# Attention 1 of a two-layer decoder: weights loaded in the stage before, first steps reordered, combined tokens in two buffers, weight splits one step later

### What is the reference?

```python
x = _layernorm(x + _L0_attn_ref(x, ...))            # self-attention, 16 heads
x = _layernorm(x + _L0_xattn_ref(x, ctx_2048, ...)) # cross-attention, 16 heads
x = _layernorm(x + _L0_ffn_ref(x, ...))             # "experts 0": 16 experts, top 2, and a shared one
x = _layernorm(x + _L1_attn_ref(x, ...))            # "attention 1"
x = _layernorm(x + _L1_xattn_ref(x, ctx_2048, ctx_2048, L1_xattn_decay))
x = _layernorm(x + _L1_ffn_ref(x, ...))             # "experts 1": 8 experts, top 2, and a shared one

def _L1_attn_ref(x, Wq, bq, Wk, bk, Wv, bv, Wo, bo):   # d = 4 heads of h = 64
    q, k, v = (to_heads(x @ W + b) ...)
    weights = softmax(einsum('bdsh,bdth->bdst', q, k) / 2)
    feats = einsum('bdst,bdth->bdsh', weights, v)
    return feats.reshape(B, S, F) @ Wo + bo

def _L1_xattn_ref(q, k, v, decay):                     # out = q * (running sum of k*v, with decay)

def _L1_ffn_ref(x, rms_weight, router_w, ...):
    h = rmsnorm(x) * rms_weight
    # softmax router, top 2 of 8, renormalised; silu(h @ gate) * (h @ up) @ down of each expert and of the shared one
```

### Which lines change?

- The loads of the four projection matrices, the biases, the selection matrix and the first two experts' weights are issued by SyncE during the first block of experts 0, into buffers that are allocated ahead of it. Before, they were issued as attention 1 began.
- In the first steps (those with no pair to prepare for experts 1) TensorE projects pair u + 1 ahead of the transposes of pair u + 2, and ScalarE copies those transposes after the projections.
- The combined tokens `y_c` have two buffers, so VectorE's weighting of a pair no longer waits for the norm of the pair before; GpSimd's root does instead.
- The weight splits run one step later: expert u + 1 in step u where it was u + 2, so the last one is done in the last step.
- GpSimd's memsets stand all behind the second fetch, where they stood ahead of the third and of the fourth.

```diff
--- before.py
+++ after.py
@@ -184,10 +184,42 @@
         idx = sb("idx", [P, 2, NB + 2], mybir.dt.int32)
         top = sb("top", [P, 4, NB])
         by_token = sb("by_token", [P, NB, 2, D])
+        ahead = LoadedAhead(ctx, nc, ins, sb)
         experts_0(nc, signals, ins, sb, need_alone, psum, x_res, ident, gate, rank_e, before, table, idx, top, by_token[:, :, 0],
-                  rows_out, by_token[:, :, 1])
+                  rows_out, by_token[:, :, 1], ahead)
         attention_experts_1(nc, signals, ins, out, sb, need_alone, psum, x_res, ident, identb, half, idx, top, by_token, rows_out,
-                            router, rms_w, rank_e[:, E0 - E1:])
+                            router, rms_w, rank_e[:, E0 - E1:], ahead)
+
+
+class LoadedAhead:
+
+
+    def __init__(self, ctx, nc, ins, sb):
+        self.ins = ins
+        self.w_all = sb("a2_w", [P, 4, KC, D])
+        self.b_qk = sb("a2_b_qk", [P, 2, KC])
+        self.b_v, self.b_o = sb("a2_b_v", [P, D]), sb("a2_b_o", [P, D])
+        self.w_in = sb("a2_w_in", [P, 2, 2, KC, P])
+        self.down_in = sb("a2_down_in", [P, 2, D])
+        self.select = sb("a2_select", [COMB0, TILES1 * P], BF16)
+        self.loaded, self.select_loaded = (ctx.enter_context(nc.semaphore("a2_" + n)) for n in ("loaded", "select_loaded"))
+        self.w_loaded = [Signal(ctx.enter_context(nc.semaphore(f"a2_w_loaded{s}")), 0, 3 * 16) for s in range(2)]
+
+    def fetch_expert(self, sp, t):
+        for n, name in enumerate(("l1m_gate", "l1m_up")):
+            sp.dma_start(self.w_in[:, t % 2, n], self.ins[name].rearrange("(c p) h -> p c h", p=P)[:, :, t * P:(t + 1) * P]) \
+                .then_inc(self.w_loaded[t % 2].sem, 16)
+        sp.dma_start(self.down_in[:, t % 2], self.ins["l1m_down"][t * P:(t + 1) * P]).then_inc(self.w_loaded[t % 2].sem, 16)
+
+    def fetch(self, sp):
+        for k, n in enumerate("qkvo"):
+            sp.dma_start(self.w_all[:, k], self.ins["l1_" + n].rearrange("(c p) n -> p c n", p=P)).then_inc(self.loaded, 16)
+        sp.dma_start(self.b_qk[:], self.ins["l1_bqk"]).then_inc(self.loaded, 16)
+        sp.dma_start(self.b_v[:], self.ins["l1_bv"].broadcast_to([P, D])).then_inc(self.loaded, 16)
+        sp.dma_start(self.b_o[:], self.ins["l1_bo"].broadcast_to([P, D])).then_inc(self.loaded, 16)
+        sp.dma_start(self.select[:], self.ins["select1"].bitcast(BF16)).then_inc(self.select_loaded, 16)
+        for t in range(2):
+            self.fetch_expert(sp, t)
 
 
 def self_attention_0(nc, signals, ins, sb_, need_alone, psum, x_res, ident, identb, half, w_qk, w_v, w_o,
...
@@ -1255,6 +1287,7 @@
                 sp.dma_start(w2_s[:], ins["l0m_sw2"].rearrange("(c p) d -> p c d", p=P)).then_inc(ws_loaded, 16)
                 sp.dma_start(w1[:], ins["l0m_w1"].rearrange("(c p) h -> p c h", p=P)).then_inc(w_loaded, 16)
                 sp.dma_start(w2[:], ins["l0m_w2"].rearrange("(c p) d -> p c d", p=P)).then_inc(w_loaded, 16)
+                ahead.fetch(sp)
                 sp.wait_ge(rows_zeroed, 16)
 
             @block.tensor
...
@@ -1791,18 +1820,9 @@
         with nc.Block() as block:
             @block.sync
             def _(sp):
-                for n in "qkvo":
-                    sp.dma_start(w[n], ins["l1_" + n].rearrange("(c p) n -> p c n", p=P)).then_inc(loaded, 16)
-                sp.dma_start(b_qk[:], ins["l1_bqk"]).then_inc(loaded, 16)
-                sp.dma_start(b_v[:], ins["l1_bv"].broadcast_to([P, D])).then_inc(loaded, 16)
-                sp.dma_start(b_o[:], ins["l1_bo"].broadcast_to([P, D])).then_inc(loaded, 16)
-                sp.dma_start(select[:], ins["select1"].bitcast(BF16)).then_inc(select_loaded, 16)
-                for t in range(TILES1):
+                for t in range(2, TILES1):
                     need(sp, w_split, t - 2, 2)
-                    for n, name in enumerate(("l1m_gate", "l1m_up")):
-                        sp.dma_start(w_in[:, t % 2, n], ins[name].rearrange("(c p) h -> p c h", p=P)[:, :, t * P:(t + 1) * P]) \
-                            .then_inc(w_loaded[t % 2].sem, 16)
-                    sp.dma_start(down_in[:, t % 2], ins["l1m_down"][t * P:(t + 1) * P]).then_inc(w_loaded[t % 2].sem, 16)
+                    ahead.fetch_expert(sp, t)
                 for g in range(NG):
                     for k in range(2):
                         need(sp, finished, g, 2 * k + 2)
@@ -1873,27 +1893,18 @@
                         if j % 2:
                             mm.then_inc(used.sem, 1)
 
-                def step(u):
-                    t, a, h = u + 2, u + 1, u - 2
-                    if 0 <= u <= LAST:
-                        need(pe, qk_copied, u, 6)
-                        for j in range(2):
-                            need(pe, att_copied, u - 1, j + 1)
-                            for k in range(H2):
-                                mm = pe.matmul(psum[:, S[j], k * P:(k + 1) * P], q_pad[:, k, j * P:(j + 1) * P],
-                                               kt[:, k // 2, j * P:(j + 1) * P], start=True, stop=True)
-                            mm.then_inc(scores.sem, 1)
-                    if 0 <= h:
-                        turn_h(h)
+                def turn(t):
                     if 0 <= t <= LAST:
                         need(pe, done["c"], t, 2)
                         need(pe, turn_copied, t - 1, 1)
-                        need(pe, ht_copied, h, 2)
+                        need(pe, ht_copied, t - 4, 2)
                         for kc in range(KC):
                             for j in range(2):
                                 mm = pe.transpose(psum[:, T, kc * PAIR + j * P:kc * PAIR + (j + 1) * P],
                                                   x_res[:, 2 * t + j, kc * P:(kc + 1) * P], ident[:])
                         mm.then_inc(turned.sem, 1)
+
+                def project(a):
                     if 0 <= a <= LAST:
                         if a == 0:
                             pe.wait_ge(loaded, 7 * 16)
@@ -1911,6 +1922,24 @@
                                 mm = pe.matmul(psum[:, V, j * D:(j + 1) * D], xt[:, a % 2, kc, j * P:(j + 1) * P],
                                                w["v"][:, kc], start=kc == 0, stop=kc == KC - 1)
                         mm.then_inc(v_done.sem, 1)
+
+                def step(u):
+                    t, a, h = u + 2, u + 1, u - 2
+                    if 0 <= u <= LAST:
+                        need(pe, qk_copied, u, 6)
+                        for j in range(2):
+                            need(pe, att_copied, u - 1, j + 1)
+                            for k in range(H2):
+                                mm = pe.matmul(psum[:, S[j], k * P:(k + 1) * P], q_pad[:, k, j * P:(j + 1) * P],
+                                               kt[:, k // 2, j * P:(j + 1) * P], start=True, stop=True)
+                            mm.then_inc(scores.sem, 1)
+                    if 0 <= h:
+                        turn_h(h)
+                    if 0 <= h:
+                        turn(t)
+                    project(a)
+                    if h < 0:
+                        turn(t)
                     if u == LAST:
                         need(pe, v_added, LAST, 1)
                         raise_(0, 0)
@@ -1993,14 +2022,18 @@
                     nc.scalar.copy(comb_t[:, n * HALF * P:(n + 1) * HALF * P], psum[0:COMB0, EXPAND[1 - n]].bitcast(BF16)) \
                         .then_inc(comb_copied, 1)
 
-                def step(u):
-                    t, a, h, c, g = u + 2, u + 1, u - 2, u + 2, u + 3
-                    if 0 <= h:
-                        copy_h(h)
+                def copy_x(t):
                     if 0 <= t <= LAST:
                         need(act, turned, t, 1)
                         need(act, v_done, t - 2, 1)
                         nc.scalar.copy(xt[:, t % 2].rearrange("p c t -> p (c t)"), psum[:, T]).then_inc(turn_copied.sem, 1)
+
+                def step(u):
+                    t, a, h, c, g = u + 2, u + 1, u - 2, u + 1, u + 3
+                    if 0 <= h:
+                        copy_h(h)
+                    if 0 <= h:
+                        copy_x(t)
                     if 0 <= u <= LAST:
                         for j in range(2):
                             need(act, max_taken, u, j + 1)
@@ -2045,7 +2080,7 @@
                     if 0 <= g <= LAST:
                         need(act, rooted["c"], g, 4)
                         for j in range(2):
-                            nc.scalar.activation(x_res[:, 2 * g + j], y_c[:, j], ACT.Identity, scale=rstd["c"][:, 0, j:j + 1],
+                            nc.scalar.activation(x_res[:, 2 * g + j], y_c[:, g % 2, j], ACT.Identity, scale=rstd["c"][:, 0, j:j + 1],
                                                  bias=shift_c[:, j:j + 1]).then_inc(done["c"].sem, 1)
                     if 0 <= c < TILES1:
                         need(act, w_loaded[c % 2], c // 2, 3 * 16)
@@ -2186,15 +2221,16 @@
                                 .then_inc(normed.sem, 1)
```

(39 more changed lines are left out.)

### What does the profiler show before the change?

How to read it: one execution, slowest core, us unless ns; L and a number is a source line. 1 busy time by engine, 2 the same in 40 slices (tenths; PEclk the granted TensorE clock), 3 DMA queues, 4 the chain that set the end, 5 groups by cost and what they waited for, 6 DMA issues and landing times. The chain is left out here.

```text
span 1050.5 us, 19209 instructions
## 1 busy us (share of the span) xinstructions
PE 830.6 (79%) x6562; PEld 568.6 (54%) x6563; DVE 623.2 (59%) x1315; ACT 440.1 (42%) x1004; POOL 416.0 (40%) x693
## 2 busy tenths in 40 slices
PE   3699989868878888876619599952877778999996
PEld 3466666523323333322206488842767666878885
DVE  6456776568787878886184111103676986555554
ACT  1133332317666666666313144422656644233221
POOL 4655443265656565633117300015667652010000
PEclk8699999959899888999759799985989898999999
DMA  3945733032222223210792333333211100000000
GB/s 103 217 81 114 189 71 63 28 94 75 68 74 77 72 68 84 63 49 2 253 366 106 105 120 120 120 120 103 71 36 56 31 1 1 1 21 1 21 22 20
DMA packets 90696, 86.27 MB, mean 82 GB/s; under 512 B 8713, under 2 KB 86497, under 8 KB 89905
## 3 DMA queue, kind: packets, MB, share of 16 engines
q1 hardware_dynamic: 87537, 76.77, 26.5%
q0 software_dynamic: 3072, 8.39, 2.5%
HBM read 39.98 MB, written 19.40 MB: 57 GB/s over the span
## 5 line engine op out<-in xcount | busy, mean ns | idle before, releaser
L1084 DVE TENSOR_REDUCE a_neg_max<-psum 128x2 f32<-128x512 f32 x256 | 165.8, 673 | 44.4 <-PE psum L973 43.5
L1036 ACT ACTIVATE stack<-psum 128x512 f32<-128x512 f32 x256 | 147.0, 596 | 67.5 <-PE psum L983 66.4
L973 PE MATMUL psum<-stack 64*128 64x256 bf16 x512 | 100.2, 294 | 22.1 <-DVE a_neg_max L1084 20.9
L1848 PE MATMUL psum<-by_token,a_w_parts 128*128 128x512 f32 x432 | 112.4, 409 | 0.0
L983 PE MATMUL psum<-stack 64*128 64x256 bf16 x512 | 99.3, 286 | 8.3 <-DMA stack<-a_max_rows 7.8
L1848 PEld LDWEIGHTS psum<-by_token,a_w_parts 128*128 128x128 f32 x432 | 82.5, 192 | 15.7
L947 PE MATMUL psum<-stack,a_v_pad 128*32 128x256 f32 x1024 | 86.4, 411 | 3.8 <-ACT a_max_rows L1011 1.7
L973 PEld LDWEIGHTS psum<-stack 64*128 64x128 bf16 x512 | 32.5, 98 | 98.2 <-DVE a_neg_max L1084 69.6
L578 DVE TENSOR_REDUCE neg_max<-psum 128x4 f32<-128x512 f32 x64 | 43.7, 685 | 50.2 <-PE psum L444 50.2
L1618 DVE COPY m_r_t<-psum 128x512 f32<-128x512 f32 x24 | 15.6, 686 | 86.0 <-PE psum L1529 86.0
L498 ACT ACTIVATE probs<-psum 128x512 f32<-128x512 f32 x64 | 38.6, 603 | 64.3 <-PE psum L423 64.3
(11 more groups left out here) (293 smaller groups left out, 1944.5 us busy)
## 6 DMA issues: line engine op xcount, KB each, us to landing
stack<-parts SPq DMA_DIRECT2D x48, 256.0 KB, 5.0
stack<-parts SPq DMA_DIRECT2D x96, 128.0 KB, 2.6
expert_rows<-m_zeros SPq DMA_DIRECT2D x1, 6144.0 KB, 25.7
m_r_tok<-expert_rows SPq DMA_DIRECT2D x12, 512.0 KB, 4.3
expert_results<-m_y_tok SPq DMA_DIRECT2D x12, 512.0 KB, 3.2
stack<-mask_scratch SPq DMA_DIRECT2D x32, 128.0 KB, 2.7
m_w<-in_l0m_w SPq DMA_DIRECT2D x1, 4096.0 KB, 22.5
m_w<-in_l0m_w SPq DMA_DIRECT2D x1, 2816.0 KB, 12.0
```

What stands on the lines that cost most here:

```text
L973: mm = pe.matmul(psum[:, B[n % 2], qc * T1:(qc + 1) * T1], head[:, 0, qc * P:(qc + 1) * P], head[:, 1], start=True, stop=True)
L1036: nc.scalar.activation(probs[:, (n ^ 1) % 8], psum[:, C[n % 2]], ACT.Exp).then_inc(exps.sem, 1)
L1084: nc.vector.tensor_reduce(neg_max[:, j, :, n % 2, n % 8 // 2], psum[:, B[n % 2]].rearrange("p (c t) -> p c t", t=T1), AX.X, ALU.max, negat ...
L1848: mm = pe.matmul(psum[:, (GATE, UP)[n][i % 2]].rearrange("p (b t) -> p b t", t=P), w_parts[:, wp, n, kc, t * P:(t + 1) * P], ht_parts[:, 4 ...
```

### How long did it take before?

| what | us |
| --- | --- |
| time before, median of 3 | 1058.52 (1056.98 to 1058.91) |
| time of the profiled execution | 1052.26 |
| its span | 1050.5 |
| PE busy over the span | 830.6 (79%) |
| DVE busy | 623.2 (59%) |
| ACT busy | 440.1 (42%) |
| POOL busy | 416.0 (40%) |

### Faster or slower?

Run time stayed within half a per cent, up by 0.46%.

| kernel | median us | executions | ratio to the kernel before |
| --- | --- | --- | --- |
| before | 1056.84 (1049.55 to 1061.63) | 22 | |
| changed | 1060.3 (1058.4 to 1064.5) | 22 | 1.0046, 95% interval 1.0029 to 1.0062 |

A forecast was written before the change was run, and what follows sets the result against it. No engine is full at attention 1's start and the handover; GpSimd's program order sets the pace. Gains of 1.5 + 0.8 + 5.1 = 7.4 us less 3.5 for the late split net about 4: 1054.5 us, range 1051 to 1058.

The forecast's parts named there:

- the sum: At the first softmax 1.5 + 0.8 + 5.1 = 7.4 us sooner; less 3.5 at the handover, net about 4 us.
- The head start of attention 1: First steps of attention 1, paced by GpSimd's program order: the first softmax comes 7.4 us sooner.
- 1.5 us at the first root: Start of attention 1: GpSimd still issues the second pair's gathers and clears buffers, so its first root comes only 1.5 us sooner.
- 0.8 us at the third fetch: GpSimd, start of attention 1: clearing no longer stands ahead of the third fetch, saving 0.8 us.
- 5.1 us before the fourth: GpSimd, second root to fourth fetch: first weight split and clearing of the combine buffer, 5.15 us, are gone from there.
- The first gathers: Front of attention 1: they land 7.33 us after the last was issued, beside weight loads; without those loads 3 to 4 us.
- The late split at the handover: Handover to experts 1: VectorE's first product waits for the last split on GpSimd, starting 3.5 us late; TensorE's next transposes wait too.
- the steps between would carry the head start on: Later steps of attention 1, alike in both orders, should carry on the 7.4 us gained at the first softmax.
- projecting ahead of the transposes: First steps of attention 1: like the second buffer for combined tokens, it shortens waits that end earlier anyway; no gain counted.
- The way to the other side: Pair steps, about 18 us each, absorb the head start while the late split still costs 3.5 us: then about 1062 us.

### Why was the prediction wrong?

I had forecast 1054.5 us, 4 us under the 1058.5 us then known of the kernel before. The kernel became about 4.9 us slower (1060.3 us; ratio 1.0046, 95% interval 1.0029 to 1.0062).

**The main cause: early loads that hold up the end of a block.** The step that failed: the sum had no term for the issue of the loads in experts 0. I counted what they took from attention 1 and treated their issue during experts 0 as free, since SyncE has little else to do there. But fourteen DMAs were added in front of the point where every engine waits for every other, the end of the first block of experts 0. In the changed kernel the first of them took SyncE 15.76 us to issue, until 547.58, behind the two expert weight matrices of 2816 and 4096 KB that it had issued just before; the thirteen behind it took 8.5 us more, and the last was out at 556.14. SyncE had been free for 16.4 us there and now needed 24.4: by these figures, as an estimate, the hold alone would have cost about half a us, and the fourteen issues without it (8.45 us on a queue that does not hold) nothing. Routing on VectorE had ended at 547.02. The second block began at 556.59, and the part from the first routing operation to there took 31.17 us where it had taken 22.08. With the fourteen loads moved into the second block, where SyncE waits for the scatter anyway, the part took 22.10 us and the kernel 1052.09 us, 8.2 us under the changed one and 0.43% under the kernel before (ratio 0.9957, 0.994 to 0.9974). The bytes were the same, so it is the issue ahead of the block's end, not the traffic, that costs the time.

The Trainium skill, "Perfetto Trace Analysis", section "DMA Instruction — HWDGE (DVE, Sync)", says that the time which a profile reports for such an instruction runs until its descriptors are generated and its issuer is free again, and that the transfers may begin before that, where more descriptors are made than the descriptor buffer holds. My reading, that a load which finds the buffer full holds its issuer, fits the traces: 15.76 us for the load right behind the two matrices, 0.37 us for the same load 17 us later. How full the buffer was is seen in none of them.

**The head start of attention 1: right, and its size too.** I had said that GpSimd's program order sets the pace there, and that the first softmax would come 7.4 us sooner; it was 7.88. The terms: 1.5 us at the first root, measured 1.69; 0.8 us at the third fetch, measured 0.68 (2.62 us from the first root to it before, 1.94 after); 5.1 us before the fourth, measured 5.11. The first gathers came early too, with 2.90 us from the last of them to VectorE's first product (3 to 4 expected, 7.48 before), but GpSimd was still at its next gathers and clearings. That kept the loads' share small: with the loads back in attention 1 and all else of the change kept, the start took 35.01 us against 33.60, so loading ahead is worth 1.4 us there. That kernel took 1054.0 us, not to be told from before (ratio 0.9992, 0.9969 to 1.0015).

**The late split at the handover: right, 3.3 us for 3.5.** The last weight split stands in the last step of the pair pipeline, VectorE's first product of experts 1 waits for it, and the gap ahead of that product grew from 2.23 to 5.49 us. With the early loads in the second block, the last split one step earlier brought the gap back to 2.23 us and the kernel from 1052.09 to 1049.56 us.

**That the steps between would carry the head start on: wrong by 3.1 us.** I had said that projecting ahead of the transposes only shortens waits that end earlier anyway, and that the later steps carry the head start on. In step 0 the projections of the next pair are now done before the transposes, so TensorE runs out of work while ScalarE is at the softmax of pair 0: it was busy 1.31 of the 4 us from 746, where it had been busy all 4. The granted clock then fell from 0.96 to 0.50, which is 1.2 GHz of 2.4, in the next 4 us, and the products with v and the output projections behind it took 1.97 and 3.40 us for 1.14 and 2.00, 2.2 us together. Step 0 took 2.3 us more, steps 1 to 7 together 0.8 more. With the loads in the second block and step 0 alone put back into its old order, the first softmax came 0.6 us later, the clock stayed at 1.00 and the trace had 2.1 us back at the next pair, but the median time did not move (1052.18 against 1052.09 us), so what this is worth in the time stays open. The Trainium skill, "TensorE: Matmul & The Clock Gate", section "What's actually happening", says that a gate sets TensorE's clock by how busy it has lately been; the stretches of this case agree.

**The way to the other side that I had named** was that the steps would absorb the head start. They took 3.1 of 7.9 us; with the 3.3 us of the late split that alone would still have left 1.5 us gained. The sum of the traces is 9.1 + 2.3 + 0.8 + 3.3 lost and 7.9 gained in the parts named; with +1.0 ahead of experts 0, -1.4 in the experts of layer 0 and -0.65 in experts 1 it makes the 6.5 us between the two profiled executions. The first is within the variation: the same mark came at 524.39 to 528.91 us in six profiled executions of kernels whose work up to there is alike. The -1.4 us stand at the first tiles of the experts of layer 0: from 52 to 56 us behind the start of the second block the granted clock was 0.86 where it had been 0.50, and the first sixteen matmuls took 4.07 us, against 5.06 in each of the other five traces. Why the clock came back sooner there is open. The -0.65 us are within what the other traces have in that part (172.7 to 173.8 us).

### What carries over to other kernels?

A load moved to an earlier stage is paid for by the engine that issues it, and at the next point where all engines meet. Before moving it, read from the trace how far that engine is from the meeting point and how much its queue still has in flight; the long issues already there (19.96 us in the kernel before, for the load issued right behind a load of 2 MB and a write of 6 MB) are the warning. Count the issues themselves too: thirteen loads of 256 KB and less took 8.5 us. Put such loads where the issuer waits anyway for something later, as behind a block's start. And where one engine's program order sets the pace, price each reordered piece at both ends: the split taken from the front came back at the handover, for 3.3 us of the 7.9.

### What did the runs show of the hardware?

- SyncE is held at the issue of a DMA while much is in flight from its queue. A load of 256 KB took 15.76 us to issue right behind 6912 KB of weights, and 0.37 us in the three runs that issued it 16 to 17 us after the last of those; with nothing in flight it was 0.39 us. The queue need not be empty: from issue and landing times, the holds ended about 6.3 us (changed kernel) and 5.2 us (before) ahead of the landing of the last transfer in front, and the loads that were not held came 5.7 to 6.2 us ahead of it. In the kernel before, a load of 256 KB issued behind a load of 2 MB and a write of 6 MB took 19.96 us:

```profile
506.21 0.46 SPq L1252 DMA_DIRECT2D expert_rows<-m_zeros  x1
506.71 19.96 SPq L1254 DMA_DIRECT2D m_w_s<-in_l0m_sw  x1
```

- A stretch of 4 us in which TensorE was busy for 1.31 us was followed by a granted clock of 0.50 in the next, and eight matmuls of 256 columns then took 3.40 us instead of 2.00.
- The 2 MB of loads beside the scatter of experts 0 had no cost that the trace shows: from the second block's start to attention 1 it was 155.02 us with them, and 155.10 us (before) and 155.35 us (loads back in attention 1) without.
